# A mixer and a six-block MLP: two plain tiles instead of three at each block's start, the normalised rows made and turned in halves

## The chip, the cores and the metric

One Trainium2 chip, eight of its cores. Every core runs the same program on 256 of the 2048 rows and sends nothing to the others, so the time of the launch is that of the slowest core. Times are device microseconds (us). The kernel before was timed three times, with a median of 326.76 us.

## What is computed

The part before the MLP (a gated state-space mixer over 512 channels) is not touched by the change. Behind it stands this, for each row of 512 values, with six blocks of 512 to 2048 to 512:

```python
def _block(x, w1, b1, w2, b2):
    h = gelu(x @ w1.T + b1)          # exact gelu, 2048 wide
    return h @ w2.T + b2 + x
...
    for i in range(6):
        x = _block(x, W1[i], B1[i], W2[i], B2[i])
        if i < 5:
            x = layernorm(x, g=LN_G[i], b=LN_B[i], eps=1e-5)
```

## The kernel before, in words

A core holds two tiles of 128 rows, A and B. One block of the MLP has 16 hidden units t = 0 to 15 of 128 hidden columns. The text uses these names:

- **uA t, uB t** (`up` on one tile, L584): the plain form, four fp32 matmuls of 128x128 on `xT_full`. In the trace each of these matmuls is two records, so a unit is 8 records. The units t < `plain(L)` take this form, tile by tile: seven in block 0, three in each later block.
- **u t** (`up` on both tiles, L596 to L598): the split form for all other units, twelve matmuls of 128x256 on `xT_hi` and `xT_lo`, which hold the high and the low part of the same rows (fp32r). It needs `xT_lo` of both tiles.
- **dA t, dB t** (`down`, L621 to L623): three matmuls of 128x512 on `h_hi` and `h_lo` of that unit and tile, added up in a PSUM bank for each tile.
- **T A, T B** (`turn`, L562): four PE transposes of the normalised tile `xn`; ScalarE (ACT) and VectorE (DVE) take two of them each out of PSUM as `xT_full`, with gamma and beta (`rows_out`, L750 and L1014).

All five engines have an order written out by hand, with semaphores between them. `steps(L)` makes the order of TensorE (PE), with K = `plain(L)`. Around a block's start it was, from the end of the block before:

```
dB12 dB13 | T A | dB14 dB15 | uA0 uA1 uA2 dA0 dA1 | T B | dA2 uB0 uB1 uB2 dB0 | u3 u4 dB1 u5 dA3 u6 dA4 ...
```

The layer norm of a tile (`norm`) starts on DVE when the last `down` of this tile has ended: it adds the PSUM bank to `base` (L992), takes `bn_stats` and `bn_aggr` (L996, L997), and makes -0.5 (var + eps), named `half` (L1001). At the same time GpSimd (POOL) adds eps (L816) and raises it to the power -0.5 (L817). DVE then polishes that with one Newton step (L1005, L1006) and writes `xn` (L1007). For tile B, `hidden_lo` of uA0 (L406), which makes the `h_lo` that dA0 needs, stands between `half` and the Newton step.

Behind T B, DVE's order was: `xT_full` of B, `xT_lo` of A (`rows_lo`, L1019), `h_lo` of uB0, `xT_lo` of B. ACT writes `xT_hi` (`rows_hi`, L757) ahead of each `xT_lo`.

Of the kernel before, what the change touches and what calls it, by code (L numbers as in the profile page):

```python
# [20 lines left out]
ALU = mybir.AluOpType  # L21
# [14 lines left out]
def mixer_mlp_kernel(nc, x, ctx_in, gates, taps, skip, w1, w2, bias1, bias2, gamma, beta, gamma_cols, beta_cols, out):  # L36
    NT, _, D = x.shape
# [6 lines left out]
    HALF = LC // 2  # L44
# [7 lines left out]
    EPS = 1e-5  # L52
    A, B = 0, 1
    BOTH = 2

    def plain(L):

        return 7 if L == 0 else 3

    LATE_DOWN = 6  # L60
    LAG = 2
# [4 lines left out]

    def steps(L):
        K, order = plain(L), []
        lag = 2
        lag_b = 4 if L == 0 else 2  # L70
        after_turn = 1
        if L == 0:
            order += [("up", 0, A), ("up", 1, A), ("last_unit", 0, B), ("up", 2, A), ("up", 3, A), ("down", 0, A),
                      ("up", 4, A), ("mix_out", 0, B), ("up", 5, A), ("up", 6, A), ("down", 1, A)]
            order += [("down", t, A) for t in range(2, K - after_turn)]
        else:
            for t in range(K):
                order.append(("up", t, A))
                if t >= lag:
                    order.append(("down", t - lag, A))  # L80
            order += [("down", t, A) for t in range(K - lag, K - after_turn)]
        order.append(("turn", L, B))
        order += [("down", t, A) for t in range(K - after_turn, K)]
        for t in range(K):
            order.append(("up", t, B))
            if t >= lag_b:
                order.append(("down", t - lag_b, B))
        next_b = K - lag_b
        for t in range(K, NH):
            order.append(("up", t, BOTH))  # L90
            if t >= K + LAG:
                order.append(("down", t - LAG, A))
            if next_b < min(t - LAG, LATE_DOWN) and (t < K + LAG or next_b <= LATE_DOWN * (t - K) // (NH - K)):
                order.append(("down", next_b, B))
                next_b += 1
        order += [("down", b, B) for b in range(next_b, LATE_DOWN)]
        order += [("down", t, A) for t in range(NH - LAG, NH - 2)]
        order += [("down", LATE_DOWN, B), ("down", NH - 2, A), ("down", LATE_DOWN + 1, B), ("down", NH - 1, A)]
        for t in range(LATE_DOWN + 2, NH):
            if t == NH - 2 and L < NL - 1:  # L100
                order.append(("turn", L + 1, A))
            order.append(("down", t, B))
        return order

    def units(L):
        return [(t, who) for what, t, who in steps(L) if what == "up"]
# [16 lines left out]
    def cols(who):  # L123
        return slice(0, 2 * P) if who == BOTH else slice(who * P, (who + 1) * P)
# [19 lines left out]
    def lo_behind(L, t, who):  # L144
        return (EARLY_LO.get((who, t), []) if L == 0 else []) + splits_behind(L, t, who)
# [15 lines left out]
    def lo_engine(L, t, who):  # L161
        return "pool" if who == A and t > 0 else "dve"
# [33 lines left out]
    with ExitStack() as ctx:  # L196
        def sb(name, shape, dt=F32, scope=ctx):
            return scope.enter_context(nc.sbuf_tensor(name, shape, dt))

        def sem(name):  # L200
            return ctx.enter_context(nc.semaphore(name))
# [12 lines left out]
        base = sb("base", [P, NT, D])  # L214
        xn = sb("xn", [P, NT, D])
# [11 lines left out]
        st2 = sb("st2", [P, 6])  # L227
        mv2 = sb("mv2", [P, 2])
        ln2 = sb("ln2", [P, 4])
        var_eps = sb("var_eps", [P, 1])  # L230
# [62 lines left out]
        def bank_view(bank, offset, dims):  # L293
            return free_view(ps, bank * 512 + offset, dims)
# [36 lines left out]
        stats2 = sem("stats2")  # L331
        power_ready = sem("power_ready")
        xn_ready = sem("xn_ready")
        x_turned = sem("x_turned")
        xT_act = sem("xT_act")
        xT_dve = sem("xT_dve")
        xT_hi_ready = sem("xT_hi_ready")
        xT_lo_ready = sem("xT_lo_ready")
        base_ready = sem("base_ready")
# [10 lines left out]
        def linker(eng, chain):  # L350

            def link(ins):
                link.count += 1
                ins.then_inc(chain, 1)
                eng.wait_ge(chain, link.count)
            link.count = 0
            return link

        def norm_no(L, X):
            return 2 * L + X + 1  # L360
# [135 lines left out]
        def _(pe):  # L496
# [55 lines left out]

            def turn(L, X):

                pe.wait_ge(xn_ready, norm_no(L, X))
                if norm_no(L, X) > 1:
                    pe.wait_ge(xT_act, HALF * (norm_no(L, X) - 1))
                if L >= 1 and norm_no(L, X) > norm_no(1, A):
                    pe.wait_ge(xT_dve, HALF * (norm_no(L, X) - 1 - NT))
                for c in range(LC):  # L560
                    bank = T_BANK_DVE if L and c >= HALF else T_BANK
                    last = pe.transpose(ps[:, bank, c * P:(c + 1) * P], xn[:, X, c * P:(c + 1) * P], ident[:])  # L562
                last.then_inc(x_turned, 1)

            def up(L, t, who):
# [105 lines left out]
        def _(act):  # L671
# [68 lines left out]

            def rows_out(L, X):

                act.wait_ge(x_turned, norm_no(L, X))
                if L == 0:
                    act.activation(xT_full[:, :, cols(X)], bank_view(T_BANK, 0, [[P, LC], [1, P]]), ACT.Copy
                                   ).then_inc(xT_act, HALF)
                    return
                for c in range(HALF):
                    at = (L - 1) * LC + c
                    act.activation(xT_full[:, c, cols(X)], ps[:, T_BANK, c * P:(c + 1) * P], ACT.Identity,  # L750
                                   bias=b_cols[:, at:at + 1], scale=g_cols[:, at:at + 1]).then_inc(xT_act, 1)
# [46 lines left out]
        def _(pool):  # L798
            link = linker(pool, pool_chain)
# [13 lines left out]
            def variance_power(L, X):  # L813

                pool.wait_ge(stats2, norm_no(L, X))
                link(pool.tensor_scalar(var_eps[:], mv2[:, 1:2], EPS, None, ALU.add))  # L816
                pool.tensor_tensor(ln2[:, 0:1], var_eps[:], half_power[:], ALU.pow).then_inc(power_ready, 1)  # L817

            def add_up(unit):
# [82 lines left out]
        def _(dve):  # L902
            link = linker(dve, dve_chain)
# [81 lines left out]
            def norm(L, X, meanwhile=None):  # L985


                if L:
                    dve.wait_ge(down_done, down_no[L - 1, NH - 1, X])
                    dve.wait_ge(base_ready, norm_no(L - 1, X))  # L990
                    source = base[:, X, :]
                    link(dve.tensor_tensor(source, ps[:, ACC_BANKS[X], :], source, ALU.add))  # L992
                else:
                    source = y1[:, X, :]
                    dve.wait_ge(y1_ready, X + 1)
                link(dve.bn_stats(st2[:], source))  # L996
                dve.bn_aggr(mv2[:], st2[:]).then_inc(stats2, 1)  # L997
                mean = mv2[:, 0:1]
                power, half, tmp, rstd = [ln2[:, i:i + 1] for i in range(4)]
                dve.wait_ge(stats2, norm_no(L, X))  # L1000
                link(dve.tensor_scalar(half, mv2[:, 1:2], EPS, -0.5, ALU.add, ALU.mult))  # L1001
                if meanwhile:
                    meanwhile()
                dve.wait_ge(power_ready, norm_no(L, X))
                link(dve.tensor_scalar(tmp, half, power, power, ALU.mult, ALU.mult))  # L1005
                link(dve.tensor_scalar(rstd, tmp, 1.5, power, ALU.add, ALU.mult))  # L1006
                dve.tensor_scalar(xn[:, X, :], source, mean, rstd, ALU.subtract, ALU.mult).then_inc(xn_ready, 1)  # L1007

            def rows_out(L, X):

# [6 lines left out]
            def rows_lo(L, X):  # L1017
                dve.wait_ge(xT_hi_ready, norm_no(L, X))
                dve.tensor_tensor(xT_lo[:, :, cols(X)], xT_full[:, :, cols(X)], xT_hi[:, :, cols(X)].bitcast(F32),  # L1019
                                  ALU.subtract).then_inc(xT_lo_ready, 1)  # L1020
# [46 lines left out]
            for L in range(NL):  # L1067
                if L:
                    norm(L, B, lambda: hidden_lo(dve, L, 0, A))
                    rows_out(L, B)  # L1070
                    rows_lo(L, A)
                for t, who in units(L):
                    if lo_engine(L, t, who) == "dve" and who != A:
                        hidden_lo(dve, L, t, who)
                    if (t, who) == (0, B):
                        rows_lo(L, B)
                    for item in lo_behind(L, t, who):
                        split_lo(dve, item)
                if L < NL - 1:
                    norm(L + 1, A)  # L1080
                    rows_out(L + 1, A)
# [67 lines left out]
```

## Time and profile before

| | |
|---|---|
| median of three runs | 326.76 us (325.93 to 327.0) |
| the profiled execution's own time | 328.9 us |
| span of its slowest core | 327.1 us |
| spans of the eight cores | 321.4 to 327.1 us |
| mean granted PE clock, by core | 0.994 to 1.000 |
| PE busy | 315.6 us (96%) |
| DVE, ACT, POOL busy | 221.9, 190.8, 120.7 us |
| share of PE in the chain that ended last | 89% |

The span is the stretch from the first to the last instruction of a core; the profiled execution has 1.8 us around it. The cores differ in their first 40 us, where the mixer waits for its loads, and run the MLP alike. A matmul's record is longer than the time after which the next one starts, so the cost of PE work is read from start to start.

### The profile page before, as it was taken

What the parts mean: (1) busy time and instruction counts of PE and PEld (TensorE: products, weight loads), DVE (VectorE), ACT (ScalarE), POOL (GpSimd) and SP (SyncE); (2) the same over time, 40 slices, a digit from 0 to 9 for tenths busy, and PEclk for the clock granted to TensorE, in tenths of its full rate; (3) what the DMA queues carried; (4) which work ended last, traced back from release to release, by engine and by line L of the source; (5) the groups of instructions that cost most, each with busy time, mean ns of one, the idle gap of its engine ahead of it and who ended that gap; (6) DMA issues with size and microseconds to landing.
All of it is one profiled execution on the core that took longest, in us unless ns stands there. A gap on an engine that the chain in (4) does not pass through costs nothing.

```text
span 327.1 us, 5646 instructions; the slowest of 8 cores (321.4 to 327.1 us)
## 1 busy us (share of the span) xinstructions
PE 315.6 (96%) x2015; PEld 278.3 (85%) x2015; DVE 221.9 (68%) x425; ACT 190.8 (58%) x369; POOL 120.7 (37%) x181
## 2 busy tenths in 40 slices
PE   7598899999999999999999999999999999999996
PEld 6386786999889998889998899998899998899984
DVE  1488985878468964569964679863679744699521
ACT  3055223889059984179972379860599750799420
POOL 1157437000359200389000596002593003799100
PEclk9799999999999999999999999999999999999999
DMA  5987009899907999218999139995069895050001
GB/s 76 189 262 285 2 0 280 240 266 256 375 35 187 280 265 299 98 21 194 276 207 386 44 82 221 284 296 245 2 154 289 152 319 212 8 189 2 0 2 64
DMA packets 18316, 57.60 MB, mean 176 GB/s; under 512 B 2672, under 2 KB 2672, under 8 KB 18288
## 3 DMA queue, kind: packets, MB, share of 16 engines
q1 hardware_dynamic: 18144, 57.23, 60.9%
q8 instruction: 17, 0.28, 0.3%
q14 instruction: 11, 0.09, 0.1%
q10 hardware_dynamic: 144, 0.00, 0.0%
HBM read 56.70 MB, written 0.52 MB: 175 GB/s over the span
## 4 chain that ended last, share of the span: by engine, by line
PE 89%; DVE 6%; DMA 3%; issue 0%; ACT 0%; SPq 0%; DVEq 0%
PE ps L621 13%; PE ps L623 13%; PE ps L622 13%; PE ps L584 13%; PE ps L596 10%; PE ps L597 10%; PE ps L598 10%; DMA lags<-taps 3%; PE ps L538 2%; PE ps L605 2%; DVE prod L962 1%; PE ps L562 1%; DVE prod L950 1%; DVE vec_both L974 1%; DVE prod L953 0%; DVE vec_both L972 0%
## 5 line engine op out<-in xcount | busy, mean ns | idle before, releaser
L596 PE MATMUL ps<-xT_hi,w_hi 128*128 128x256 f32 x296 | 82.1, 277 | 0.0
L598 PE MATMUL ps<-xT_hi,w_lo 128*128 128x256 f32 x296 | 82.0, 277 | 0.0
L597 PE MATMUL ps<-xT_lo,w_hi 128*128 128x256 f32 x296 | 82.0, 277 | 0.0
L737 ACT ACTIVATE h_hi<-ps,b 128x256 fp32r<-128x256 f32 (+1 forms) x111 | 49.4, 445 | 44.0 <-PE ps L598 32.1
L816 POOL TENSOR_SCALAR var_eps<-mv 128x1 f32<-128x1 f32 x12 | 2.6, 217 | 157.1 <-DVE mv L997 157.1
L406 DVE TENSOR_TENSOR h_lo<-ps,h_hi 128x256 fp32r<-128x256 f32 (+1 forms) x101 | 38.4, 382 | 30.9 <-ACT ps L738 30.7
L596 PEld LDWEIGHTS ps<-xT_hi,w_hi 128*128 128x128 f32 x296 | 55.6, 188 | 3.4
L597 PEld LDWEIGHTS ps<-xT_lo,w_hi 128*128 128x128 f32 x296 | 55.7, 188 | 2.8
L598 PEld LDWEIGHTS ps<-xT_hi,w_lo 128*128 128x128 f32 x296 | 55.6, 188 | 0.0
L738 ACT ACTIVATE ps<-ps,b 128x256 f32<-128x256 f32 (+1 forms) x101 | 42.9, 425 | 0.0
L621 PE MATMUL ps<-w_hi_b,h_hi 128*128 128x512 f32 x96 | 38.1, 397 | 0.0
L623 PE MATMUL ps<-w_hi_b,h_lo 128*128 128x512 f32 x96 | 37.8, 394 | 0.0
L622 PE MATMUL ps<-w_lo_b,h_hi 128*128 128x512 f32 x96 | 37.6, 392 | 0.0
L621 PE MATMUL ps<-w_hi_a,h_hi 128*128 128x512 f32 x89 | 37.0, 416 | 0.0
L391 DVE TENSOR_TENSOR w_lo<-w_raw,w_hi 128x1024 fp32r<-128x1024 f32 x26 | 32.6, 1253 | 5.4 <-ACT w_hi L717 5.4
L622 PE MATMUL ps<-w_lo_a,h_hi 128*128 128x512 f32 x89 | 35.2, 396 | 0.0
L623 PE MATMUL ps<-w_hi_a,h_lo 128*128 128x512 f32 x89 | 35.0, 393 | 0.0
L847 POOL TENSOR_TENSOR base<-base,vec_both 128x128 f32<-128x128 f32 x40 | 34.2, 885 | 0.8
L584 PEld LDWEIGHTS ps<-xT_full,w_raw 128*128 128x128 f32 x256 | 30.3, 192 | 4.0 <-issue 2.3
L750 ACT ACTIVATE xT_full<-ps,b_cols,g_cols 128x128 f32<-128x128 f32 x20 | 8.1, 453 | 43.6 <-PE ps L562 43.6
L584 PE MATMUL ps<-xT_full,w_raw 128*128 128x128 f32 x256 | 31.3, 277 | 1.0 <-DVE prod L962 1.0
L841 POOL TENSOR_TENSOR base<-xn,vec_both 128x128 f32<-128x128 f32 x40 | 29.3, 762 | 0.1
(96 smaller groups left out, 549.7 us busy)
## 6 DMA issues: line engine op xcount, KB each, us to landing
w_raw<-w SPq DMA_DIRECT2D x71, 512.0 KB, 11.6
w_raw_late<-w SPq DMA_DIRECT2D x25, 512.0 KB, 8.8
vec_b<-bias SPq DMA_DIRECT2D x6, 256.0 KB, 12.6
vec_both<-gamma SPq DMA_DIRECT2D x5, 256.0 KB, 9.9
vec_both<-beta SPq DMA_DIRECT2D x5, 256.0 KB, 11.3
lags<-taps SPq DMA_DIRECT2D x4, 256.0 KB, 10.2
ca<-ctx_in SPq DMA_DIRECT2D x2, 256.0 KB, 7.6
y<-x SPq DMA_DIRECT2D x2, 256.0 KB, 9.0
```

The source lines that it names most:

```text
L391: eng.tensor_tensor(flat(lo), flat(raw), flat(hi).bitcast(F32), ALU.subtract).then_inc(w_lo_ready, 1)
L406: eng.tensor_tensor(h_lo[:, t, c], full, h_hi[:, t, c].bitcast(F32), ALU.subtract).then_inc(h_ready[lo_engine(L, t, who)], 1)
L584: last = pe.matmul(ps[:, bank, 0:P], raw_pair("w1", L, t // 2)[:, t % 2, c * P:(c + 1) * P], xT_full[:, c, cols(who)], start=(c == 0), sto ...
L596: pe.matmul(acc_h, hi, xT_hi[:, c, :], start=(c == 0), stop=False)
L597: pe.matmul(acc_h, hi, xT_lo[:, c, :], start=False, stop=False)
L598: last = pe.matmul(acc_h, lo, xT_hi[:, c, :], start=False, stop=(c == LC - 1))
L621: pe.matmul(acc, h_hi[:, t, rows], hi, start=(t == 0), stop=False)
L622: pe.matmul(acc, h_hi[:, t, rows], lo, start=False, stop=False)
L623: pe.matmul(acc, h_lo[:, t, rows], hi, start=False, stop=(t == NH - 1)).then_inc(down_done, 1)
L737: act.activation(h_hi[:, t, c], source, ACT.Gelu, bias=bias)
L738: act.activation(into, source, ACT.Gelu, bias=bias).then_inc(gelu_done, 1)
L847: last = pool.tensor_tensor(into, into, vec_beta[:, part], ALU.add)
```

## The change

- In blocks 1 to 5, two units are plain, not three. The third becomes a split unit (u2).
- DVE adds eps (`var_eps`) behind `bn_aggr`; POOL only takes the power. `half` is made from `var_eps`.
- `xn` is written in two instructions of 256 columns. PE turns the left half when it is there (`left_ready`), and ACT takes it when it is turned (`left_turned`); DVE still waits for the whole (`x_turned`).
- In blocks 1 to 5, DVE makes `xT_lo` of B straight after `xT_lo` of A, and the `h_lo` of uB0 behind both.

```diff
     def plain(L):
-        return 7 if L == 0 else 3
+        return 7 if L == 0 else 2
...
             def turn(L, X):
-                pe.wait_ge(xn_ready, norm_no(L, X))
...
                 for c in range(LC):
+                    if c == 0:
+                        pe.wait_ge(left_ready, norm_no(L, X))
+                    if c == HALF:
+                        pe.wait_ge(xn_ready, norm_no(L, X))
...
+                    if c == HALF - 1:
+                        last.then_inc(left_turned, 1)
                 last.then_inc(x_turned, 1)
...
             def rows_out(L, X):
-                act.wait_ge(x_turned, norm_no(L, X))
+                act.wait_ge(left_turned if L else x_turned, norm_no(L, X))
...
             def variance_power(L, X):
                 pool.wait_ge(stats2, norm_no(L, X))
-                link(pool.tensor_scalar(var_eps[:], mv2[:, 1:2], EPS, None, ALU.add))
                 pool.tensor_tensor(ln2[:, 0:1], var_eps[:], half_power[:], ALU.pow).then_inc(power_ready, 1)
...
-                dve.bn_aggr(mv2[:], st2[:]).then_inc(stats2, 1)
+                link(dve.bn_aggr(mv2[:], st2[:]))
...
+                dve.tensor_scalar(var_eps[:], mv2[:, 1:2], EPS, None, ALU.add).then_inc(stats2, 1)
                 dve.wait_ge(stats2, norm_no(L, X))
-                link(dve.tensor_scalar(half, mv2[:, 1:2], EPS, -0.5, ALU.add, ALU.mult))
+                link(dve.tensor_scalar(half, var_eps[:], -0.5, None, ALU.mult))
...
-                dve.tensor_scalar(xn[:, X, :], source, mean, rstd, ALU.subtract, ALU.mult).then_inc(xn_ready, 1)
+                for part, signal in ((slice(0, D // 2), left_ready), (slice(D // 2, D), xn_ready)):
+                    dve.tensor_scalar(xn[:, X, part], source[:, part], mean, rstd, ALU.subtract, ALU.mult
+                                      ).then_inc(signal, 1)
...
                 for t, who in units(L):
+                    if L and (t, who) == (0, B):
+                        rows_lo(L, B)
                     if lo_engine(L, t, who) == "dve" and who != A:
                         hidden_lo(dve, L, t, who)
-                    if (t, who) == (0, B):
+                    if (L, t, who) == (0, 0, B):
                         rows_lo(L, B)
```

On PE, from uA0 of a later block to the first matmul of the first split unit, the kernel before has these rows (L584 a plain `up`, x12 three units; L621 to L623 a `down`; L562 the turn of B; L596 the split `up`):

```order
L584 MATMUL ps<-xT_full,w_raw 128x128 x12
L621 MATMUL ps<-w_hi_a,h_hi 128x512
L622 MATMUL ps<-w_lo_a,h_hi 128x512
L623 MATMUL ps<-w_hi_a,h_lo 128x512
L621 MATMUL ps<-w_hi_a,h_hi 128x512
L622 MATMUL ps<-w_lo_a,h_hi 128x512
L623 MATMUL ps<-w_hi_a,h_lo 128x512
L562 MATMUL ps<-ident,xn 128x128 x4
L621 MATMUL ps<-w_hi_a,h_hi 128x512
L622 MATMUL ps<-w_lo_a,h_hi 128x512
L623 MATMUL ps<-w_hi_a,h_lo 128x512
L584 MATMUL ps<-xT_full,w_raw 128x128 x12
```

The same stretch of PE in the changed kernel, where L591 is the plain `up`, L628 to L630 the `down`, L567 the turn and L603 the split `up`:

```order
L591 MATMUL ps<-xT_full,w_raw 128x128 x8
L628 MATMUL ps<-w_hi_a,h_hi 128x512
L629 MATMUL ps<-w_lo_a,h_hi 128x512
L630 MATMUL ps<-w_hi_a,h_lo 128x512
L567 MATMUL ps<-ident,xn 128x128 x4
L628 MATMUL ps<-w_hi_a,h_hi 128x512
L629 MATMUL ps<-w_lo_a,h_hi 128x512
L630 MATMUL ps<-w_hi_a,h_lo 128x512
L591 MATMUL ps<-xT_full,w_raw 128x128 x8
L603 MATMUL ps<-xT_hi,w_hi 128x256
```

Ahead of T B there are now two plain units and one `down` instead of three and two; between T B and the first split unit there are one `down` and two plain units instead of two `down` (the second is dB0, behind the last row shown of before) and three plain units. The order of PE is now:

```
dB12 dB13 | T A | dB14 dB15 | uA0 uA1 dA0 | T B | dA1 uB0 uB1 | u2 u3 dB0 u4 dA2 u5 dA3 dB1 u6 dA4 ...
```

On DVE, from the norm of tile B at a block's start to the first weight split, the kernel before has (L406 is first the `h_lo` of uA0 and then that of uB0; L1019 first `xT_lo` of A, then of B):

```order
L992 TENSOR_TENSOR base<-ps,base 128x512
L996 BN_STATS st<-base 128x6
L997 BN_AGGR mv<-st 128x2
L1001 TENSOR_SCALAR ln<-mv 128x1
L406 TENSOR_TENSOR h_lo<-ps,h_hi 128x128
L1005 TENSOR_SCALAR ln<-ln 128x1
L1006 TENSOR_SCALAR ln<-ln 128x1
L1007 TENSOR_SCALAR xn<-base,mv,ln 128x512
L1014 TENSOR_SCALAR xT_full<-ps,g_cols,b_cols 128x128 x2
L1019 TENSOR_TENSOR xT_lo<-xT_full,xT_hi 128x4x128
L406 TENSOR_TENSOR h_lo<-ps,h_hi 128x128
L1019 TENSOR_TENSOR xT_lo<-xT_full,xT_hi 128x4x128
```

In the changed kernel the same stretch of DVE reads (L1006 is the new `var_eps`, L1008 `half`, L408 `hidden_lo`, L1028 `xT_lo` of A and of B):

```order
L998 TENSOR_TENSOR base<-ps,base 128x512
L1002 BN_STATS st<-base 128x6
L1003 BN_AGGR mv<-st 128x2
L1006 TENSOR_SCALAR var_eps<-mv 128x1
L1008 TENSOR_SCALAR ln<-var_eps 128x1
L408 TENSOR_TENSOR h_lo<-ps,h_hi 128x128
L1012 TENSOR_SCALAR ln<-ln 128x1
L1013 TENSOR_SCALAR ln<-ln 128x1
L1015 TENSOR_SCALAR xn<-base,mv,ln 128x256 x2
L1023 TENSOR_SCALAR xT_full<-ps,g_cols,b_cols 128x128 x2
L1028 TENSOR_TENSOR xT_lo<-xT_full,xT_hi 128x4x128 x2
L408 TENSOR_TENSOR h_lo<-ps,h_hi 128x128
```

The `h_lo` of uA0 stands one instruction further behind the start of the norm, `xn` is two instructions, and the second `xT_lo` has passed the `h_lo` of uB0.

## Rows read from the trace of the kernel before

**Rows 1.** The page: busy time by engine, and PE's granted clock in 40 slices.

```profile
PE 315.6 (96%) x2015; PEld 278.3 (85%) x2015; DVE 221.9 (68%) x425; ACT 190.8 (58%) x369; POOL 120.7 (37%) x181
...
PEclk9799999999999999999999999999999999999999
```

**Rows 2.** PE's timeline at one block's start: start us, us, what, [idle before].

```profile
182.19 0.40 PE L623 MATMUL ps<-w_hi_b,h_lo 128*128 128x512 f32 x1
182.42 0.60 PE L562 MATMUL ps<-ident,xn 128*128 128x128 f32 x4
...
184.25 2.84 PE L584 MATMUL ps<-xT_full,w_raw 128*128 128x128 f32 x24
186.85 0.47 PE L621 MATMUL ps<-w_hi_a,h_hi 128*128 128x512 f32 x1
...
187.69 0.47 PE L621 MATMUL ps<-w_hi_a,h_hi 128*128 128x512 f32 x1
...
188.46 0.60 PE L562 MATMUL ps<-ident,xn 128*128 128x128 f32 x4
188.81 0.48 PE L621 MATMUL ps<-w_hi_a,h_hi 128*128 128x512 f32 x1
...
189.70 2.98 PE L584 MATMUL ps<-xT_full,w_raw 128*128 128x128 f32 x24
...
193.21 0.28 PE L596 MATMUL ps<-xT_hi,w_hi 128*128 128x256 f32 x1
...
194.58 0.28 PE L596 MATMUL ps<-xT_hi,w_hi 128*128 128x256 f32 x1
...
195.94 0.40 PE L621 MATMUL ps<-w_hi_a,h_hi 128*128 128x512 f32 x1
...
196.64 0.28 PE L596 MATMUL ps<-xT_hi,w_hi 128*128 128x256 f32 x1
```

**Rows 3.** PE's timeline: the first plain units of the next block.

```profile
230.86 2.84 PE L584 MATMUL ps<-xT_full,w_raw 128*128 128x128 f32 x24
```

**Rows 4.** Timeline of DVE, POOL and ACT around the same block's start.

```profile
181.76 0.55 DVE L1007 TENSOR_SCALAR xn<-base,mv,ln 128x512 f32<-128x512 f32 x1
...
184.45 0.69 DVE L992 TENSOR_TENSOR base<-ps,base 128x512 f32<-128x512 f32 x1 [0.66 <-PE ps L623]
...
186.12 0.15 DVE L1001 TENSOR_SCALAR ln<-mv 128x1 f32<-128x1 f32 x1
186.25 0.22 POOL L816 TENSOR_SCALAR var_eps<-mv 128x1 f32<-128x1 f32 x1 [3.22 <-DVE mv L997]
186.31 0.29 DVE L406 TENSOR_TENSOR h_lo<-ps,h_hi 128x128 fp32r<-128x128 f32 x1
...
186.55 0.56 POOL L817 TENSOR_TENSOR ln<-var_eps,half_power 128x1 f32<-128x1 f32 x1
...
187.15 0.27 DVE L1005 TENSOR_SCALAR ln<-ln 128x1 f32<-128x1 f32 x1 [0.55 <-POOL ln L817]
...
187.46 0.22 DVE L1006 TENSOR_SCALAR ln<-ln 128x1 f32<-128x1 f32 x1
...
187.71 0.55 DVE L1007 TENSOR_SCALAR xn<-base,mv,ln 128x512 f32<-128x512 f32 x1
```

**Rows 5.** Timeline of ACT and DVE behind the turn of B, same block.

```profile
189.09 0.81 ACT L750 ACTIVATE xT_full<-ps,b_cols,g_cols 128x128 f32<-128x128 f32 x2 [1.34 <-PE ps L562]
189.10 0.73 DVE L1014 TENSOR_SCALAR xT_full<-ps,g_cols,b_cols 128x128 f32<-128x128 f32 x2 [0.84 <-PE ps L562]
...
189.74 0.68 DVE L1019 TENSOR_TENSOR xT_lo<-xT_full,xT_hi 128x512 fp32r<-128x512 f32 x1
189.93 0.63 ACT L757 ACTIVATE xT_hi<-xT_full 128x512 fp32r<-128x512 f32 x1
...
191.76 0.88 DVE L1019 TENSOR_TENSOR xT_lo<-xT_full,xT_hi 128x512 fp32r<-128x512 f32 x1
```

**Rows 6.** PE's timeline at the start of block 0: uA0 and uA1.

```profile
38.55 2.05 PE L584 MATMUL ps<-xT_full,w_raw 128*128 128x128 f32 x16 [0.96 <-DVE prod L962]
```

More of the change, by code:

```diff
@@ L333, in mixer_mlp_kernel @@
         xn_ready = sem("xn_ready")
+        left_ready = sem("left_ready")
         x_turned = sem("x_turned")
+        left_turned = sem("left_turned")
         xT_act = sem("xT_act")
@@ L988, in norm @@
                 if L:
+                    source = base[:, X, :]
+                    dve.wait_ge(base_ready, norm_no(L - 1, X))
                     dve.wait_ge(down_done, down_no[L - 1, NH - 1, X])
-                    dve.wait_ge(base_ready, norm_no(L - 1, X))
-                    source = base[:, X, :]
                     link(dve.tensor_tensor(source, ps[:, ACC_BANKS[X], :], source, ALU.add))
```

## The prediction

> **What bounds the kernel now.** I read the page first. PE is busy 96% of the span and its granted clock is nine tenths of full speed or more from the third slice on [rows 1]. So in the six blocks an edit is worth what it takes off PE or adds to PE's waits. I then read PE's timeline at one block's start, from start to start. The next block's first plain unit starts at 230.86 and this one's at 184.25 [rows 2, 3], so a block lasts 46.61 us. What does PE do in the 8.96 us from uA0 (184.25) to the first split unit u3 (193.21)? Three plain units of A take 2.60, 0.87 each; the first `down` behind them takes 0.77 (187.69 to 188.46, where T B starts); T B takes 0.35; a split unit takes 1.37 (193.21 to 194.58), a later `down` 0.70 (195.94 to 196.64) [rows 2]. Without waits dA1 would follow dA0 at 187.62, and it starts at 187.69; uB0 would follow dA2 at 189.58, and it starts at 189.70. PE's waits here are about 0.2 us in all. The third view, DVE and POOL in the same stretch, shows why: the norm of B starts at 184.45, `h_lo` of uA0 is done at 186.60, a quarter of a microsecond before dA0 starts at 186.85, and `xn` of B is done at 188.26, 0.20 before T B [rows 2, 4]. Three plain units and two `down` cover this chain with almost nothing to spare.
>
> **What the change takes off PE.** Per later block two plain units (uA2, uB2, 2 x 0.87) become one split unit (1.37): 0.37 less. No `down` is removed; dB0 and dA2 only move behind u2. That is all there is to gain on PE, beside the 0.2 of waits: 0.57 per block at most, 2.8 us over five blocks.
>
> **What it does to the cover.** Times of the shown block serve, with uA0 at 184.25 and DVE's norm of B at 184.45, which nothing ahead of them changes: `xn` of A was done at 182.31, just in time for T A at 182.42, when PE was due too (182.19 and 0.23) [rows 2, 4].
>
> dA0. PE is through with uA0 and uA1 at 184.25 + 1.73 = 185.98. The `h_lo` of uA0 keeps its place behind `half`, and `var_eps` comes in ahead of that. It is a one-column operation on `mv` as `half` was: 0.15, and 0.04 until the next linked instruction starts (187.15 + 0.27 to 187.46) [rows 4]. So `half` starts at 186.31, not 186.12, `hidden_lo` at 186.50, done 186.79; with a hand-over of 0.11 (182.31 to 182.42) dA0 starts at 186.90. **PE waits 0.92**, where it waited for nothing.
>
> T B. The chain that it waits for gets shorter in front: POOL's 0.22 for eps and 0.08 behind it go, DVE's 0.19 comes. POOL started 0.13 after `half` did (186.12 to 186.25); it now starts the power 0.13 after DVE's 186.31, at 186.44, done at 187.00; the Newton step follows at 187.04, 187.35, and `xn` at 187.60, 0.11 earlier than at 187.71 [rows 4]. The price of a half of `xn` has no row. Below, it is half of 0.55, 0.27. Above, the Newton step's first instruction has the same two scalar operands on one column and takes 0.27 by itself, so a large part of 0.55 is fixed: halfway between 0.27 (one column) and 0.55 (512) lies 0.41 for 256 columns [rows 4]. I take 0.41, since the form is the same. The two halves in a row end after 0.74: two instructions of L1014 take 0.73 together, less than twice one [rows 5]; the bounds are 0.55 and 0.82. The left half is done at 188.01 and T B starts at 188.12. PE, through with dA0 at 186.90 + 0.77 = 187.67, **waits 0.45**. The right half is done at 188.34, PE takes it at 188.45 (0.15 more) and T B ends at 188.63, before 188.81, although half the cover has gone.
>
> The Trainium skill, VectorE: DVE Perf Modes, section on the TRN2 errata, says that an instruction with an SBUF source pays a fixed extra latency and that many small tiles pay it each; this speaks against the halves, and the 0.27 of one column against 0.55 of 512 agrees. Worked out from that page's figures (about 150 cycles fixed, two elements a cycle, 0.96 GHz), a half is an estimated 0.29 us, and the sum below would be about 0.8 us smaller.
>
> Behind T B. dA1 takes 0.77, so uB0 can start at 189.40. ACT's `xT_full` of the left half comes 0.45 after T B's start (0.63 as before, from 188.46 to 189.09, less two transposes): 188.57 to 189.38, in time. DVE's comes 0.46 after the right half's start: 188.91 to 189.64; uB0 needs it from its third matmul, 189.84. No wait; uB0 and uB1 end at 191.13 [rows 2, 5].
>
> u2. It needs `xT_lo` of B. ACT makes `xT_hi` of B from 189.68 to 190.31; DVE makes `xT_lo` of A from 189.68 (0.68, done 190.36) and of B from 190.40 (0.88, done 191.28) [rows 5]. PE starts u2 at 191.39 less some overlap; I take 191.35: **0.2 of wait**. The `h_lo` of uB0, which now stands behind both, is wanted by dB0 only 2.7 us later: nothing. Had DVE kept the old order, `xT_lo` of B would come at least 0.3 later (0.29 at L406) and this wait be 0.5.
>
> **The sum.** uA0 to u2 is 7.10, not 8.96, and u2, dB0 and dA2, which before lay inside the 8.96 or were not there, add 1.37 + 0.70 + 0.70. That makes 9.87 against 8.96: **0.9 slower per block, 4.55 over five**. In block 0 PE waits for DVE's products before uA0 (0.96) [rows 6]; the norm of A lies ahead of them in DVE's order, so `var_eps` (0.19) and the second half (0.19) push PE by 0.38, bounds 0.19 and 0.46. The norm of B in block 0 is hidden behind plain `down` work. Together 4.9: the profiled execution would go from 328.9 to 333.8. It lies 2.1 above the median of the runs, so against 326.76 I predict **331.6**.
>
> **Bounds.** With halves at 0.27 and 0.55 and both `xT_lo` at 0.68, u2 starts at 191.00: 0.56 per block, 3.0 with block 0. With 0.41 and 0.82, and `xT_lo` at 0.88 twice, it starts at 191.67: 1.23 per block, 6.6. The forecast's own range is 329.8 to 333.4.
>
> **Rivals.** (1) Faster: the chain is covered after all, and PE keeps the 0.57 per block; with block 0's 0.38 that is 324.3. It decides at dA0: `h_lo` of uA0 would have to be done by 185.9, while the norm's first 1.67 us (184.45 to 186.12) stand ahead of it on DVE, on rows that the change leaves as they are. Chance 0.07. (2) No change: the wait at dA0 stays, and all behind it is covered: T B at 187.67, u2 at 190.53, 0.09 per block, 327.6 with block 0. For it: T B's cover is short by only 0.45 in my sum. Against: the power and the Newton step have rows. PE has no other idle time in a block that could swallow the waits. Chance 0.09. (3) Much slower: PE's waits cost it the clock. After the wait of 0.96 in block 0 the granted clock stays at 9 tenths or more [rows 1, 6], and the new waits are no longer; but they return in every block. If PE ran from T B to u2 at the lower level, 1.2 GHz, this stretch of 2.9 us of work would double, five times: 346. The Trainium skill, TensorE: Matmul & The Clock Gate, section on a second HAM failure mode, tells of a kernel whose frequent short idles made the clock swing; no row here shows that. Chance 0.03. A `down` that waits for its `h_lo` further in the block, as PE now comes to dA2 sooner behind u2, would also end above the range; chance 0.03.
>
> **How the numbers follow.** The forecast holds 0.78. A measurement of this kernel tells about 0.3%, 1 us, from no change. Slower by more: 0.78 + 0.03 + 0.03 = 0.84; within: 0.09; faster: 0.07. The range reaches from 327.0, into the second rival, to 333.4; it leaves out the first rival, the third and some of the forecast's tails.
>
> **What would show it.** In each later block PE idles about 0.9 ahead of the first `down`, released by DVE's `h_lo` (L408); about 0.45 and 0.15 ahead of the turn's two halves, by `xn` (L1015); 0 to 0.5 ahead of L603, by `xT_lo` (L1028). A block lasts 47.5 us. A half of `xn` takes 0.41. It would be wrong if `hidden_lo` ran earlier than its place tells, if the halves overlapped more, or if PE waited in the middle of a block.

## The result, and the profile after

The changed kernel is slower: a median of 336.23 us in four executions (334.73 to 337.8) against 326.88 in the four of before, a ratio of 1.0283 with a 95% interval of 1.0238 to 1.0328. Executions in which the cores of one die ran at a visibly lower clock than the other cores are left out of all medians and ratios of a launch here. The forecast had the sign and the place; its size, 4.9, is about half of the 9.35 measured, and 336.23 lies outside the range.

The page of the changed kernel, slowest core: busy time by engine, the granted clock in 40 slices, and the shares of the chain that ended last.

```profile
PE 316.6 (95%) x1995; PEld 278.8 (83%) x1995; DVE 227.3 (68%) x449; ACT 190.7 (57%) x359; POOL 105.9 (32%) x164
...
PEclk9999999997999999999999999999999999999999
...
PE 78%; DVE 10%; DMA 8%; issue 1%; SPq 1%; POOL 1%; ACT 0%; DVEq 0%; POOLq 0%
```

PE is busy about as long as before [rows 1], in a span that is 6.9 longer, and its share of the last chain falls from 89% to 78%: PE did not get more work, it waits. (Part of the fall is a late load on this core, see below.) Where it waits shows in PE's timeline of one block's start on core 1, which answers to [rows 2] (L591 plain `up`, L628 `down`, L567 turn, L603 split `up`; start us, us, what, [idle before <- releaser]).

```profile
179.47 0.65 PE L567 MATMUL ps<-ident,xn 128*128 128x128 f32 x4
...
181.34 1.95 PE L591 MATMUL ps<-xT_full,w_raw 128*128 128x128 f32 x16
184.10 0.47 PE L628 MATMUL ps<-w_hi_a,h_hi 128*128 128x512 f32 x1 [0.81 <-DVE h_lo L408]
...
185.35 0.81 PE L567 MATMUL ps<-ident,xn 128*128 128x128 f32 x4 [0.31 <-DVE xn L1015]
185.91 0.48 PE L628 MATMUL ps<-w_hi_a,h_hi 128*128 128x512 f32 x1
...
186.69 1.95 PE L591 MATMUL ps<-xT_full,w_raw 128*128 128x128 f32 x16
188.53 0.36 PE L603 MATMUL ps<-xT_hi,w_hi 128*128 128x256 f32 x1
188.72 0.28 PE L604 MATMUL ps<-xT_lo,w_hi 128*128 128x256 f32 x1
...
227.30 0.64 PE L567 MATMUL ps<-ident,xn 128*128 128x128 f32 x4
```

uA0 and uA1 take 1.73, so PE waits 1.03 ahead of dA0 (181.34 to 184.10 is 2.76). With 0.77 for dA0 the turn could start at 184.87 and starts at 185.35: 0.48. The four transposes take 0.56, not 0.35, as the second pair waits for the right half. u2 starts 7.19 after uA0, and the block, from turn of A to turn of A, lasts 47.83 (179.47 to 227.30), 1.2 more than the 46.6 of before [rows 2, 3].

DVE and POOL in the same stretch, answering to [rows 4, 5] (L1006 `var_eps`, L1008 `half`, L823 the power, L1015 `xn`, L1023 `xT_full`, L1028 `xT_lo`):

```profile
183.28 0.15 DVE L1006 TENSOR_SCALAR var_eps<-mv 128x1 f32<-128x1 f32 x1
183.47 0.15 DVE L1008 TENSOR_SCALAR ln<-var_eps 128x1 f32<-128x1 f32 x1
183.58 0.55 POOL L823 TENSOR_TENSOR ln<-var_eps,half_power 128x1 f32<-128x1 f32 x1 [3.65 <-DVE var_eps L1006]
183.66 0.29 DVE L408 TENSOR_TENSOR h_lo<-ps,h_hi 128x128 fp32r<-128x128 f32 x1
184.17 0.46 POOL L408 TENSOR_TENSOR h_lo<-h_full,h_hi 128x128 fp32r<-128x128 f32 x1
...
184.73 0.93 DVE L1015 TENSOR_SCALAR xn<-base,mv,ln 128x256 f32<-128x256 f32 x2
186.19 0.73 DVE L1023 TENSOR_SCALAR xT_full<-ps,g_cols,b_cols 128x128 f32<-128x128 f32 x2 [0.53 <-PE ps L567]
186.84 0.68 DVE L1028 TENSOR_TENSOR xT_lo<-xT_full,xT_hi 128x512 fp32r<-128x512 f32 x1
187.68 0.70 DVE L1028 TENSOR_TENSOR xT_lo<-xT_full,xT_hi 128x512 fp32r<-128x512 f32 x1 [0.16 <-ACT xT_hi L764]
```

`h_lo` of uA0 ends at 183.95, 2.61 after uA0 started, and the two halves of `xn` take 0.93 in a row, where the whole took 0.55 [rows 4].

Block 0 answers to [rows 6]: PE's wait for DVE's products grew from 0.96 to 1.18, and from DVE's `y` (26.33) to uA0 it is 6.90 here and was 6.51 on core 2 before, 0.39 more.

```profile
33.23 2.05 PE L591 MATMUL ps<-xT_full,w_raw 128*128 128x128 f32 x16 [1.18 <-DVE prod L968]
```

All this is alike on all cores, and makes 6.4 on the fastest one. The slowest, core 6, has something else on top, in block 0. ACT's and PE's rows there, and the clock of the stretch behind (columns of the last two rows: us, busy by engine, PEclk, DMA share, GB/s):

```profile
75.27 1.06 ACT L724 ACTIVATE w_hi_a<-w_raw 128x1024 fp32r<-128x1024 f32 x1 [4.79 <-DMA w_raw<-w]
...
78.07 0.47 PE L628 MATMUL ps<-w_hi_b,h_hi 128*128 128x512 f32 x1 [4.13 <-DVE h_lo L408]
```

```profile
76.00:80.00 4.00, 1.93 (x8) 1.71 (x9) 3.42 (x5) 4.00 (x9) 0.00 (x0) 0.81 1.03 320
80.00:84.00 4.00, 4.00 (x19) 3.60 (x19) 1.69 (x3) 1.18 (x4) 0.00 (x0) 0.76 1.04 385
```

A weight load of block 1 came late, DVE stood behind the missing split, PE waited 4.13, and then its clock was partly at the lower level (1.2 GHz): 0.81 and 0.76 of full speed in the two stretches of 4 us. From uA0 of block 0 to the turn of A of block 1, core 6 took 56.6, core 1 50.6. Core 0 waits 2.4 for the same load here, and in the kernel before core 0 waits 2.0 and PE loses 1.4, so before the change, too, the cores do not run the MLP quite alike.

### The profile page after: what moved, and what is told of

Read it like the earlier page. It is cut to its first block, busy times and chain, and to the rows that moved or that the text cites. A ratio compares the mean times of both kernels' runs of the same rounds, so it can differ in the third digit from the quotient of the medians.

```text
span 334.0 us, 5588 instructions; the slowest of 8 cores (327.8 to 334.0 us)
## 1 busy us (share of the span) xinstructions
PE 316.6 (95%) x1995; PEld 278.8 (83%) x1995; DVE 227.3 (68%) x449; ACT 190.7 (57%) x359; POOL 105.9 (32%) x164
## 4 chain that ended last, share of the span: by engine, by line
PE 78%; DVE 10%; DMA 8%; issue 1%; SPq 1%; POOL 1%; ACT 0%; DVEq 0%; POOLq 0%
PE ps L628 12%; PE ps L630 12%; PE ps L629 12%; PE ps L603 10%; PE ps L604 10%; PE ps L605 10%; PE ps L591 7%; DMA w_raw<-w 5%; DMA lags<-taps 3%; PE ps L567 2%; PE ps L612 2%; DVE prod L968 1%; DVE st L1002 1%; DVE prod L956 1%; DVE base L998 1%
## 5 line engine op out<-in xcount | busy, mean ns | idle before, releaser
L603 PE MATMUL ps<-xT_hi,w_hi 128*128 128x256 f32 x316 | 88.7, 281 | 0.0
L605 PE MATMUL ps<-xT_hi,w_lo 128*128 128x256 f32 x316 | 88.3, 279 | 0.0
L604 PE MATMUL ps<-xT_lo,w_hi 128*128 128x256 f32 x316 | 88.3, 279 | 0.0
L823 POOL TENSOR_TENSOR ln<-var_eps,half_power 128x1 f32<-128x1 f32 x12 | 6.6, 550 | 183.1 <-DVE var_eps L1006 183.1
L603 PEld LDWEIGHTS ps<-xT_hi,w_hi 128*128 128x128 f32 x316 | 59.9, 190 | 3.5
L604 PEld LDWEIGHTS ps<-xT_lo,w_hi 128*128 128x128 f32 x316 | 60.2, 190 | 3.0
L605 PEld LDWEIGHTS ps<-xT_hi,w_lo 128*128 128x128 f32 x316 | 59.9, 190 | 0.0
L408 DVE TENSOR_TENSOR h_lo<-ps,h_hi 128x256 fp32r<-128x256 f32 (+1 forms) x101 | 39.2, 391 | 27.4 <-ACT ps L745 26.5
L628 PE MATMUL ps<-w_hi_b,h_hi 128*128 128x512 f32 x96 | 38.4, 400 | 4.1 <-DVE h_lo L408 4.1
L628 PE MATMUL ps<-w_hi_a,h_hi 128*128 128x512 f32 x89 | 36.2, 407 | 4.3 <-DVE h_lo L408 4.3
L630 PE MATMUL ps<-w_hi_b,h_lo 128*128 128x512 f32 x96 | 38.0, 396 | 0.0
L630 PE MATMUL ps<-w_hi_a,h_lo 128*128 128x512 f32 x89 | 34.9, 392 | 0.0
L393 DVE TENSOR_TENSOR w_lo_a<-w_raw,w_hi_a 128x1024 fp32r<-128x1024 f32 x20 | 25.1, 1254 | 9.3 <-ACT w_hi_a L724 9.2
L591 PEld LDWEIGHTS ps<-xT_full,w_raw 128*128 128x128 f32 x208 | 25.0, 192 | 3.4 <-DVE prod L968 1.4
L724 ACT ACTIVATE w_hi<-w_raw 128x1024 fp32r<-128x1024 f32 x26 | 27.6, 1063 | 0.0
```

The lines of the kernel that those rows point to most:

```text
L393: eng.tensor_tensor(flat(lo), flat(raw), flat(hi).bitcast(F32), ALU.subtract).then_inc(w_lo_ready, 1)
L408: eng.tensor_tensor(h_lo[:, t, c], full, h_hi[:, t, c].bitcast(F32), ALU.subtract).then_inc(h_ready[lo_engine(L, t, who)], 1)
L591: last = pe.matmul(ps[:, bank, 0:P], raw_pair("w1", L, t // 2)[:, t % 2, c * P:(c + 1) * P], xT_full[:, c, cols(who)], start=(c == 0), sto ...
L603: pe.matmul(acc_h, hi, xT_hi[:, c, :], start=(c == 0), stop=False)
L604: pe.matmul(acc_h, hi, xT_lo[:, c, :], start=False, stop=False)
L605: last = pe.matmul(acc_h, lo, xT_hi[:, c, :], start=False, stop=(c == LC - 1))
```

## The experiments

One measure is steadier than the time of a launch: the span of its **fastest core**. Over all executions it is 321.3 to 322.1 for the kernel before (median 321.5) and 327.8 to 328.6 for the changed one (327.9), 6.4 apart. The table has it for all kernels, with the block's length from turn of A to turn of A (median over the cores and blocks 1 to 4 of the profiled execution), and what lies outside the slowest core's span.

| kernel | block, us | fastest core, median | outside the span | ratio to before |
|---|---|---|---|---|
| before | 46.64 | 321.5 | 1.8 to 1.9 | 1 |
| changed | 47.84 | 327.9 | 2.5 to 3.0 | 1.0283, again 1.0218 |
| two plain units, nothing else | 49.10 | 333.7 | 1.9 (once 2.7) | 1.0375 (1.0298 to 1.0451) |
| all edits, three plain units | 46.44 | 321.05 | 2.0 to 2.1 | 0.9991 (0.9929 to 1.0052) |
| changed, `xn` whole | 47.92 | 328.0 | 2.2 (one execution) | one, 335.27 us |
| changed, old order of `xT_lo` | 49.08 | 333.6 | 2.1 (once 2.9) | 1.0352 (1.0289 to 1.0415) |
| changed, eps on POOL | 48.05 | 329.15 | 2.5 to 2.6 | 1.0223 (1.0148 to 1.0297) |
| changed, both `down` ahead of T B | 47.85 | 328.6 | 2.2 to 2.5 | 1.0254 (1.0178 to 1.033) |
| three plain, two pieces of the change | 46.41 | 320.3 | 1.8 to 1.9 | 0.9954 (0.9916 to 0.9993), 0.9971 (0.9933 to 1.0009) |

**The changed kernel again, twice.** No edit.

> The changed kernel as it is, to have more executions of all eight cores. In its first profile a later block lasts 47.83 us on every core against 46.64 before, 1.2 more per block; five blocks and 0.4 in block 0 make 6.4 on the median core (329.0 against 322.7). The median of the runs moved by 9.35. Theory 1, Cover: the change costs every core 6.4, and the remaining 3 are the draw of which core is last (in the first profile core 6 waited 4.8 once, in block 0, for a weight load). It expects the median core again 6.0 to 6.8 above that of before, and the weight wait on other cores or on none; ratio 1.018 to 1.030. Theory 2, Loads: the new order makes weights arrive late in block 0 or 1. It expects such a wait of 2 to 5 us on at least one core in this profile too, and on none or few of the kernels with three plain units.

One execution counts for the median (335.78). The fastest core is 327.8 to 328.6 in all eight, and the median core of the profile 329.45, 6.75 above that of before. Four cores waited for the weight load, 1.6 to 2.8, which is what Loads expected of this profile. In the profiles of the other kernels such waits stand too: with all edits and three plain units 2.1 on one core, with two plain units alone 1.5 to 4.2 on five. Over all profiles the longest wait is 1.9 to 2.4 with three plain units (four profiles) and 1.6 to 4.8 with two (eight). So the waits come with or without the change; whether they are longer with it these profiles leave open, and the next run asks what that could cost.

> The changed kernel once more, beside the next one, to see what part of its loss is in the slowest core's draw and what is outside the span. Theory Cover with the draw: fastest core 327.8 to 328.6; the slowest core lies 3.5 to 7 above the fastest, as it does before (2.3 to 6.7); about 2.4 to 3.1 lie outside the span against 1.8 to 1.9; ratio 1.020 to 1.028. Rival (the change also makes cores late, by weights): slowest minus fastest core 1.5 or more above that of before, in the median of the undisturbed executions.

Five executions with a median of 334.18, ratio 1.0218 (1.0158 to 1.0279); outside the span 2.46 to 2.92. Over all ten of the changed kernel the slowest core lies 2.9 to 7.0 above the fastest (median 5.1), over the 33 of before that ran beside the experiments 2.3 to 6.7 (4.5). The medians are 0.6 apart, well inside both spreads: the rival's 1.5 is not there, so late loads can be no large part of the loss.

**Two plain units alone.**

```diff
-        return 7 if L == 0 else 3
+        return 7 if L == 0 else 2
```

> The kernel before with two plain units in the later blocks and none of the other edits. Theory Cover: the chain of the norm of B is the old one. h_lo of uA0 is done 2.35 after uA0 starts, so PE waits 0.7 ahead of dA0; xn is done at 4.0, so it waits 0.9 ahead of the turn; xT_lo of B stands behind the h_lo of uB0 and comes at 8.2, so u2 waits 1.2. A block is about 2.1 longer than before, 48.7; 10.5 in all on the median core, ratio 1.03 or more. Rival (the added instructions on DVE are what costs, not the missing cover): a block is 46.3 to 46.7 and the ratio 1.00.

PE's timeline of one block's start, core 5 (L584 plain `up`, L621 `down`, L562 turn, L596 split `up`):

```profile
134.43 1.95 PE L584 MATMUL ps<-xT_full,w_raw_late 128*128 128x128 f32 x16
136.93 0.47 PE L621 MATMUL ps<-w_hi_a,h_hi 128*128 128x512 f32 x1 [0.55 <-DVE h_lo L406]
...
138.48 0.66 PE L562 MATMUL ps<-ident,xn 128*128 128x128 f32 x4 [0.62 <-DVE xn L1007]
...
142.90 0.36 PE L596 MATMUL ps<-xT_hi,w_hi 128*128 128x256 f32 x1 [1.03 <-DVE xT_lo L1019]
```

The three waits are where Cover puts them, and there is no instruction added on DVE. The block is 2.5 longer than before, where I worked out 2.1. The edits behind the missing plain unit thus give back half of what it costs: 333.7 becomes 327.9.

**All edits, three plain units.**

```diff
-        return 7 if L == 0 else 2
+        return 7 if L == 0 else 3
```

> The changed kernel with three plain units in the later blocks: all the other edits alone. Theory Cover: the chain ends in time again behind the old cover; per block the wait of 0.12 ahead of uB0 goes, and a wait of 0.05 to 0.1 for the right half at the turns comes; block 0 costs 0.4. Ratio 0.998 to 1.003, a block 46.5 to 46.7. Rival (the added DVE instructions cost by themselves): each block 0.4 to 1.0 longer, ratio 1.007 to 1.016.

PE, core 0 (L567 turn, L591 plain `up`, L628 `down`):

```profile
132.10 2.84 PE L591 MATMUL ps<-xT_full,w_raw_late 128*128 128x128 f32 x24
134.86 0.47 PE L628 MATMUL ps<-w_hi_a,h_hi 128*128 128x512 f32 x1
...
136.32 0.60 PE L567 MATMUL ps<-ident,xn 128*128 128x128 f32 x4
136.68 0.48 PE L628 MATMUL ps<-w_hi_a,h_hi 128*128 128x512 f32 x1
```

dA0 comes 0.16 later than three units take (2.76 after uA0, not 2.60), and the turn does not wait. The added instructions cost nothing in the sum where the old cover stands: the block is 0.2 shorter than before, and block 0 takes about half of what the five blocks save. Together with the run above this shows that the loss is the removed plain unit's cover.

**`xn` whole.**

```diff
-                        pe.wait_ge(left_ready, norm_no(L, X))
-                    if c == HALF:
                         pe.wait_ge(xn_ready, norm_no(L, X))
...
-                for part, signal in ((slice(0, D // 2), left_ready), (slice(D // 2, D), xn_ready)):
-                    dve.tensor_scalar(xn[:, X, part], source[:, part], mean, rstd, ALU.subtract, ALU.mult
-                                      ).then_inc(signal, 1)
+                dve.tensor_scalar(xn[:, X, :], source, mean, rstd, ALU.subtract, ALU.mult).then_inc(xn_ready, 1)
```

> The changed kernel with xn of a tile written in one instruction, as before, and PE's turn waiting for the whole. In the trace of the changed kernel the two halves take 0.88 to 0.93 together, and the whole took 0.55. Theory Cover (the halves cost more than they bring): the turn of B ends 0.2 sooner, the wait of 0.05 at the turn of A goes, block 0 gains 0.35: 1.2 to 1.7 faster than the changed kernel, a block of 47.5 to 47.6. Rival (the halves hide part of the chain, as they let ACT begin early): 0.5 to 1.5 slower than the changed kernel.

Both were wrong. PE and DVE, core 1 (L1012 `xn`, L565 turn, L601 split `up`):

```profile
184.73 0.60 DVE L1012 TENSOR_SCALAR xn<-base,mv,ln 128x512 f32<-128x512 f32 x1
```

```profile
185.48 0.63 PE L565 MATMUL ps<-ident,xn 128*128 128x128 f32 x4 [0.45 <-DVE xn L1012]
186.64 1.98 PE L589 MATMUL ps<-xT_full,w_raw 128*128 128x128 f32 x16
188.57 0.35 PE L601 MATMUL ps<-xT_hi,w_hi 128*128 128x256 f32 x1
```

The turn starts 0.13 later and does not stop in its middle, and the split unit starts at the same time to 0.04 (uA0 is at 181.35 here). The early left half and the late right half cancel: in this kernel the halving of `xn` is worth nothing in either direction.

**The old order of `xT_lo`.**

```diff
-                    if L and (t, who) == (0, B):
-                        rows_lo(L, B)
...
-                    if (L, t, who) == (0, 0, B):
+                    if (t, who) == (0, B):
```

> The changed kernel with DVE's old order behind the turn of B: xT_lo of A, h_lo of uB0, xT_lo of B. The fastest core of a launch is the steadiest measure so far (321.3 to 322.0 before, 327.8 to 328.6 for the changed kernel). Theory Cover: with two plain units xT_lo of B is wanted about 0.1 after it is there; behind the h_lo of uB0, which waits for ACT's gelu, it comes 0.8 to 1.0 later and all of it is a wait ahead of u2: a block 48.6 to 48.9, fastest core 332 to 333.5. Rival (the order of these two does not matter): fastest core 327.8 to 328.6.

```profile
192.35 0.35 PE L603 MATMUL ps<-xT_hi,w_hi 128*128 128x256 f32 x1 [1.13 <-DVE xT_lo L1028]
```

This PE row (core 6) shows the whole loss at u2. The new order is worth 1.2 per block, the largest of the edits, because `h_lo` of uB0 waits for ACT's gelu and held up `xT_lo` behind it. The prediction had put "at least 0.3" on it. Without it the other edits together bring nothing: the fastest core is at 333.6 here and at 333.7 with two plain units and none of the edits, as what they save ahead of u2 only lengthens the wait at u2.

**eps on POOL again.**

```diff
+                link(pool.tensor_scalar(var_eps[:], mv2[:, 1:2], EPS, None, ALU.add))
...
-                dve.tensor_scalar(var_eps[:], mv2[:, 1:2], EPS, None, ALU.add).then_inc(stats2, 1)
```

> The changed kernel with eps added by POOL again. Theory Cover: h_lo of uA0 comes 0.19 earlier, but the power, and with it xn of B, 0.11 later; PE's wait ahead of dA0 shrinks and the one ahead of the turn grows by more: a block 0.1 longer, block 0 0.2 shorter, fastest core 327.8 to 328.8. Rival (dA0's wait for h_lo sets the time by itself, as the largest wait): 0.15 to 0.2 shorter per block, fastest core 326.8 to 327.3.

PE, core 3:

```profile
131.92 0.78 PE L567 MATMUL ps<-ident,xn 128*128 128x128 f32 x4
132.45 0.48 PE L628 MATMUL ps<-w_hi_b,h_hi 128*128 128x512 f32 x1
...
133.92 1.95 PE L591 MATMUL ps<-xT_full,w_raw_late 128*128 128x128 f32 x16
136.49 0.47 PE L628 MATMUL ps<-w_hi_a,h_hi 128*128 128x512 f32 x1 [0.62 <-DVE h_lo L408]
138.00 0.81 PE L567 MATMUL ps<-ident,xn 128*128 128x128 f32 x4 [0.58 <-DVE xn L1015]
```

dA0 comes 0.19 sooner (2.57 after uA0, not 2.76), the wait at the turn grows from 0.31 to 0.58: the two waits are one chain, and the last wait counts. The block is 0.2 longer, twice what I expected, and the fastest core, at 329.15, lies above the 327.8 to 328.8 forecast: the turn of A, too, now takes 0.53 from its start to the next `down` (131.92 to 132.45; 0.41 in the changed kernel), since its right half is late.

**Both `down` ahead of the turn.**

```diff
-        after_turn = 1
+        after_turn = 1 if L == 0 else 0
```

> The changed kernel with PE's order uA0 uA1 dA0 dA1, turn of B, uB0: the one down that stood behind the turn stands ahead of it. Theory Cover: the wait at the turn (0.5) goes, and what covered xT_full of B behind the turn is gone: PE waits 0.5 ahead of uB0 instead. Fastest core 327.5 to 328.5, a block within 0.1 of 47.83. Rival (the wait at the turn is a loss of its own): a block 0.4 to 0.5 shorter, fastest core 325.5 to 326.2.

```profile
186.00 0.60 PE L567 MATMUL ps<-ident,xn 128*128 128x128 f32 x4
187.02 2.09 PE L591 MATMUL ps<-xT_full,w_raw 128*128 128x128 f32 x16 [0.42 <-ACT xT_full L757]
```

The turn (core 1) waits for nothing, and uB0 waits 0.42 for `xT_full`. The block is the same to 0.01: a wait moved, not removed. The fastest core is 0.7 slower. Of that, 0.3 lies in the last block, which takes 53.00 from its turn of A to the end, and 52.70 in the changed kernel: there the changed kernel's turn of B does not wait, so moving the `down` removes nothing and the 0.42 ahead of uB0 is added. The rest stays open.

**Three plain units with the two pieces that cost nothing**, on the kernel before: ACT takes the left half when it is turned, DVE makes both `xT_lo` in a row.

```diff
+                    if c == HALF - 1:
+                        last.then_inc(left_turned, 1)
...
-                act.wait_ge(x_turned, norm_no(L, X))
+                act.wait_ge(left_turned if L else x_turned, norm_no(L, X))
...
+                    if L and (t, who) == (0, B):
+                        rows_lo(L, B)
...
-                    if (t, who) == (0, B):
+                    if (L, t, who) == (0, 0, B):
```

> The kernel before (three plain units, xn whole, eps on POOL) with two pieces of the change: ACT takes the left half of a turned tile when PE has turned it, and DVE makes xT_lo of A and of B in a row. Theory Cover: nothing is lost, as the chain of the norm is the old one, and PE's wait of 0.12 ahead of uB0 goes: a block 46.4 to 46.55, fastest core 320.6 to 321.2, ratio 0.997 to 0.999. Rival (the pieces do nothing with three plain units): a block 46.64, fastest core 321.4 to 321.7, ratio 1.000.

> The kernel before with the left half taken early by ACT and both xT_lo in a row, once more: fastest core 320.1 to 320.8 against 321.3 to 322.1, outside the span 1.8 to 1.9, ratio 0.994 to 0.998. If the first result was a draw of the slowest core: ratio 0.998 to 1.003 with the same fastest cores.

```profile
129.76 0.60 PE L563 MATMUL ps<-ident,xn 128*128 128x128 f32 x4
...
136.16 0.48 PE L624 MATMUL ps<-w_hi_a,h_hi 128*128 128x512 f32 x1
...
136.94 2.86 PE L587 MATMUL ps<-xT_full,w_raw_late 128*128 128x128 f32 x24
139.56 0.48 PE L624 MATMUL ps<-w_hi_a,h_hi 128*128 128x512 f32 x1
...
176.18 0.60 PE L563 MATMUL ps<-ident,xn 128*128 128x128 f32 x4
```

On PE (core 0) uB0 follows dA2 after 0.78, where it took 0.89 [rows 2]; the block is 46.42 (129.76 to 176.18). The fastest core is 1.2 faster than before, and the medians are 325.85 and 325.94. The first ratio excludes 1, the second does so barely not: a gain of 0.3 to 0.5%, and the best of the kernels here.

## Why the prediction was right or wrong

- **What bounds, and where the change would lose**: right. PE waits ahead of dA0 and at T B, on the releasers that were forecast (`h_lo`, `xn`), and a little at u2. dA0 1.03 (forecast 0.92), the turn 0.48 (0.45), inside the turn 0.21 (0.15), u2 about 0.1 (0.2); u2 starts 7.19 after uA0 (7.10).
- **"0.9 slower per block"**: this term was mis-sized: 0.91 forecast, 1.20 by the traces (47.84 against 46.64). Of the 0.29 missing, 0.09 lie between uA0 and u2. 0.05 lie at the turn of A, which takes 0.41 to the next `down` and took 0.36: the forecast said that nothing ahead of uA0 changes, but the two halves of `xn` of A end later than the whole did. 0.08 lie in the first split unit, which now follows plain matmuls: its first matmul takes 0.19 (188.53 to 188.72), later ones 0.115; before, a `down` stood in between and paid that. The last 0.07 lies in the split part behind it, where three units take 1.41 from start to start and one mostly did before, with 1.36 usual; why, I have not traced.
- **The price of a half of `xn`**: 0.41 is what the shortest halves take. Two instances in a row took 0.74 in block 0, as forecast. In the later blocks they take 0.88 and 0.93, above my bound of 0.82; single halves range over 20 instances as this view of L1015 has them, and the whole of before as that of L1007 has it (slowest core of each; min, median, max ns):

```profile
L1015 DVE TENSOR_SCALAR xn<-base,mv,ln x20: 412/506/559, 89.4 to 287.1; 128x256 f32<-128x256 f32 x20
L1007 DVE TENSOR_SCALAR xn<-base,mv,ln x10: 545/546/548, 88.4 to 281.0; 128x512 f32<-128x512 f32 x10
```

  The Trainium skill, GPSIMD Engine Reference, section Specifications, says that POOL shares its SBUF interfaces with VectorE and contends with some of its instructions. The trace agrees as far as it goes: at 184.73 POOL's `h_lo` and `base` run beside the slow halves, and over the eight cores the 16 halves without POOL work beside them took 0.41, the 176 with it 0.41 to 0.56 (median 0.51). But the whole `xn` of before took 0.55 beside POOL work too, as at 187.71 [rows 4], where it is POOL's own instruction that took longer:

```profile
187.08 0.47 POOL L406 TENSOR_TENSOR h_lo<-h_full,h_hi 128x128 fp32r<-128x128 f32 x1
...
187.83 0.74 POOL L406 TENSOR_TENSOR h_lo<-h_full,h_hi 128x128 fp32r<-128x128 f32 x1 [0.29 <-ACT h_full L738]
```

  No run took POOL's work away, so contention as the cause of the slow halves is argued, not shown.
- **The errata rule** of the Trainium skill (VectorE: DVE Perf Modes, section on the TRN2 errata) agrees with the rows: 0.41 for half the columns against 0.55. The 0.29 from its figures was too low for this form.
- **Block 0**: 0.38 forecast, 0.39 measured.
- **The order of the two `xT_lo`**: in the sum it was right that u2 hardly waits. Its worth was misjudged: at least 0.3 forecast, 1.2 measured, since I left out that the `h_lo` ahead of it waits for ACT.
- **"It lies 2.1 above the median of the runs, so against 326.76 I predict 331.6"**: this step failed most. It carries a core's loss over to the launch as it is. The forecast is 4.45 short of the 9.35. The core's own loss is 6.4, inside the bounds of 3.0 to 6.6, so 1.5 of that is the mis-sized block. The launch lost more. Medians of all executions counted, 33 of before beside the experiments and 10 of the changed kernel, are 328.03 and 335.66: 7.6 apart, 1.2 more than the core. Two differences make that up: 0.8 outside the span (1.9 to 2.7), and 0.6 in how far the slowest core lies behind the fastest (4.5 to 5.1, well inside their spread); medians of parts need not add up exactly. The remaining 1.7 of the 9.35 is the draw: the 326.88 lies 1.15 below that median of before, the 336.23 lies 0.57 above that of the changed kernel. The range was made for the core's work and held no term for the launch.
- **The rivals**: faster and no change did not come. The clock did not fall behind the new waits of about 1 us (core 1's is 1.00 from 80 us to the end); the one fall in the changed kernel's page, on core 6, followed a wait of 4.13. No `down` further in a block waits: from 130 to 230 us core 1 has the waits at dA0 and T B and no other above 0.06.
- **Open**: why 0.8 more lie outside the span. Two plain units alone mostly do not bring it (1.9, once 2.7), nor do the edits with three (2.0 to 2.1); kernels with both show 2.1 to 3.0.

## What to carry to other kernels

Work that the bounding engine does in a slower form than it could (here the plain units) can be the cover of a chain on other engines: before it is removed, add up the chain that it hides, from the last input to the first consumer, and compare. Two waits on one chain are not a sum: here, shortening the front of the chain, or moving a piece of work from behind the second wait to ahead of it, at best moved the idle time. And a forecast for a launch of eight cores needs terms for the slowest core's lead and for what lies outside the span, or a range that is wider by their spread.

## What the runs showed of the hardware that I had not expected

A weight load in block 0 that ACT waits for, 1.6 to 4.8 us on the worst core, stands in each of the twelve profiles, with every kernel; on core 6 it cost PE 4.13, and the granted clock was at the lower level for part of what followed (0.81 from 76 to 80 us, 0.76 from 80 to 84). The first matmul of a split unit or of a `down` behind plain fp32 ones or transposes takes about 0.08 longer from start to start: 188.53 to 188.72 for 256 columns, where 0.115 is usual, and 0.31 for 512 columns, where 0.23 is (179.88 to 180.19 behind the turn of A on core 1).
